# Expert tokens turned by the DMA: two half-precision parts scattered in place of fp32 rows, in a fused attention and mixture-of-experts kernel

## The chip, the cores and the metric

The kernel runs on one core of one Trainium2 chip. The metric is device time in microseconds, the median of the runs. One execution is taken with the hardware profiler; all durations and rows below come from it. TensorE is called PE here, VectorE DVE, ScalarE ACT, GpSimd POOL, and SyncE, which only issues DMAs, SP.

## The reference

x has 8 batches of 512 tokens of 256 numbers. First comes linear attention with 16 heads, then a residual and a layer norm (the result is called x1), then a mixture of experts with 16 routed experts (4 per token, chosen from 2 of 4 groups) and a shared one, again with residual and layer norm. In short:

```
q, k = elu(x@Wq+bq)+1, elu(x@Wk+bk)+1;  v = x@Wv+bv
attn = q @ (k^T v) per head;  gate = sigmoid(x@Wg+bg)
x1 = layernorm(x + gate*attn @ Wo + bo)
scores = softmax(x1 @ gate_w.T);  4 of 16 experts per token, weights c = their scores
y = sum over experts e of c[t,e] * (silu(x1@w1[e]) * (x1@w3[e])) @ w2[e]
z = silu(x1@ws1)*(x1@ws3) @ ws2
out = layernorm(x1 + y + z)
```

## The kernel before

Everything is computed to nearly fp32 accuracy from 16-bit parts: a number is split into `hi` (fp16) and `lo` (the rest, as bf16), and a product is three matmuls, hi*hi, hi*lo and lo*hi (`product`, line 1147).

**Attention batches.** Eight batches run as a software pipeline over PE, ACT and DVE. In `batch(b)` the attention of batch b is computed while x1 of batch b - 1 is normalised (ACT, `normalize_x1`, line 507, in place in `x_all`), turned by PE (`transpose_x`), split (`x1t_hi` and `x1t_lo`), routed (`routing_head`, `routing_tail`), and while the tokens of b - 2 get slots (`assign_slots`): a slot is a row in `expert_in0` or `expert_in1`, DRAM tensors in which each expert has a region. Expert weights are loaded and split in passing (`load_stage`, `split_hi`, `split_lo`). POOL scatters the fp32 rows of x1 (1 KB each) into the slots by indirect DMA, 4 per 128 tokens (`dispatch`, line 433). SP fills the spare rows with zeros, 512 KB at a time (`fill_spare`, line 290), and later the end of each expert's region (`fill_end`, line 294).

**Waves and pairs.** The experts work in two waves of four batches. A wave has 48 pairs; a pair is two tiles of 128 slots, 256 slots of one expert, so there are 96. For pair g:

- SP reads its row number from `pair_row` and loads 256 rows, 256 KB, into one of four buffers `xs` (`load_xs`, line 325), when `xs_transposed` says that the buffer is free.
- PE turns them by four fp32 transposes (`transpose_xs`, line 1334) into `t_bank`, two pairs ahead of use. ACT copies to fp16 (`xst_hi`, line 613), DVE subtracts to bf16 (`xst_lo`, line 1023).
- PE waits for `xst_lo_ready`, does 12 `up` matmuls (`up_pair`), ACT takes silu of one half (line 634), DVE multiplies by the other (line 1036), ACT casts (line 642), DVE subtracts (line 1044), and PE does 6 `down` matmuls (`down_pair`) after the `up` of pair g + 2. ACT copies the result out of PSUM (`ys_copy`) and SP stores it in `expert_out` (`store_ys`).
- PE reads the expert's number from `pair_chunk` into a register for each pair (`chunk_of`).

The order on each engine is written out by hand. On SP it is `group`, line 340: for each pair the load of pair g + 4, in groups 7 to 10 of wave 0 a `fill_end` for wave 1, and the store of pair g - 3. Beside the pairs of wave 0 POOL scatters the tokens of wave 1, tied to `h_ready`, and DVE plans wave 1; beside the pairs of wave 1 POOL gathers the results of wave 0 (`gather`, line 443) and DVE adds them to x1 + z in `x_all` (`combine`, line 1048), which `add_shared` (line 995) has made. After the last pair come the shared experts of the last batches, the gathers of wave 1, the sums, the last norm and the stores.

The fp32 x1 stays in `x_all` all the time; `add_shared(n)` waits until the scatters of batch n have read it.

Code that the change touches, with the line numbers of the profile:

Of the kernel before, what the change touches and what calls it, by code (L numbers as in the profile page):

```python
# [32 lines left out]
def attention_and_experts(nc: bass.Bass, x, Wq, bq, Wk, bk, Wv, bv, Wg, bg, Wo, bo,  # L33
# [34 lines left out]
    xs_dram = [nc.dram_tensor(f"expert_in{w}", (SLOTS, D), F32, kind="Internal").ap() for w in range(WAVES)]  # L68
    ys_dram = [nc.dram_tensor(f"expert_out{w}", (NPAIR * PAIR, D), F32, kind="Internal").ap() for w in range(WAVES)]

    with ExitStack() as ctx:
# [10 lines left out]
        x_all = sb("x_all", [P, NB, TT, D])  # L82
        x_in = sb("x_in", [P, TT, D])
# [10 lines left out]
        zeros = wa_flat[:, 0:FILL_ROWS * D // P]  # L94
        end_zeros = wa_flat[:, 0:PAIR * D // P].rearrange("p (t d) -> p t d", d=D)
# [77 lines left out]
        xsT_hi = [sb(f"xsT_hi{i}", [P, KC, 2 * P], HI) for i in range(3)]  # L173
        xsT_lo = [sb(f"xsT_lo{i}", [P, KC, 2 * P], LO) for i in range(3)]
# [13 lines left out]
        xsT_hi.append(wa_hi[:, 1, 2 * PAIR:].rearrange("p (c n) -> p c n", c=KC))  # L188
        xsT_lo.append(wa_lo[:, 1, 2 * PAIR:].rearrange("p (c n) -> p c n", c=KC))
# [3 lines left out]
        a_pair = bias_heads[:, :, :].rearrange(flat)  # L193

# [41 lines left out]
        xs_transposed, xst_hi_ready, xst_lo_ready = sem("xs_transposed"), sem("xst_hi_ready"), sem("xst_lo_ready")  # L236
# [23 lines left out]
        def _(sp):  # L260
# [37 lines left out]

            def next_x(b):
                sp.wait_ge(x_biased, b)  # L300
                load_x(b)
# [11 lines left out]
            next_x(3)  # L313
            next_stage(2)
            for b in range(2, 5):
# [35 lines left out]
            with sp.Fori(0, E) as i:  # L351
                fill_end(0, i)
            sp.wait_ge(rows_ready, 1)
# [1108 lines left out]
```

## Time and profile before

| what | value |
|---|---|
| runs | 2824.31, 711.1 and 706.73 us, median 711.1 |
| profiled execution | 709.35 us |
| its span | 707.6 us |
| mean granted PE clock | 0.907 of full |
| PE busy | 528.9 us, 75% |
| DVE busy | 427.3 us, 60% |
| ACT busy | 300.9 us, 43% |
| POOL busy | 288.4 us, 41% |
| DMA moved | 118.63 MB, mean 168 GB/s |

The span runs from the first to the last instruction; some 2 us lie around it. Matmul records overlap (a matmul's 0.27 us of record begins 0.11 us after the last one's), so PE's busy time doesn't show it at its peak.

### The profile page before, as it was taken

Reading aid. Unit: us, or ns where it says so; the run is one execution under the profiler, and the core shown is the slowest. Engines: PE = TensorE matmul, PEld = TensorE weight load, DVE = VectorE, ACT = ScalarE, POOL = GpSimd, SP = SyncE. Lnnn points to the kernel's source line nnn. Section 1 sums busy time; section 2 is a strip of 40 time slices with the busy share of each in tenths; the row PEclk is TensorE's granted clock in tenths of the full one; section 3 lists DMA queues with packets and bytes.
Section 4 is the critical chain, followed back from the end, with each engine's and each line's share of the span. In section 5 each row is a group of like instructions: output and inputs, shape, how many; then the busy total and the mean of one; then the engine's idle time right before and its main releaser. Section 6 shows DMA issues by size and latency. Waiting matters only on the chain.

```text
span 707.6 us, 13463 instructions
## 1 busy us (share of the span) xinstructions
PE 528.9 (75%) x3532; PEld 362.2 (51%) x3555; DVE 427.3 (60%) x1200; ACT 300.9 (43%) x659; POOL 288.4 (41%) x334
## 2 busy tenths in 40 slices
PE   1999886989897698788887789688888779756300
PEld 1445443645544367666665568466666666423200
DVE  3447783776764866665763345466757556645584
ACT  2545562526523434545645456354645445111000
POOL 1000136456537403554553001535436251775664
PEclk9999998899999899999999999899999889887655
DMA  7022527285542304767777676677767653332332
GB/s 214 1 74 76 183 82 263 82 306 216 191 159 78 101 9 130 231 229 232 245 242 257 223 230 204 182 230 221 240 204 237 210 179 129 105 120 67 120 109 99
DMA packets 64091, 118.63 MB, mean 168 GB/s; under 512 B 9760, under 2 KB 23088, under 8 KB 64048
## 3 DMA queue, kind: packets, MB, share of 16 engines
q1 hardware_dynamic: 51216, 84.55, 36.7%
q0 software_dynamic: 12288, 33.57, 15.0%
q8 instruction: 19, 0.31, 0.2%
q14 instruction: 24, 0.20, 0.1%
q10 hardware_dynamic: 544, 0.00, 0.0%
HBM read 55.17 MB, written 62.91 MB: 167 GB/s over the span
## 4 chain that ended last, share of the span: by engine, by line
PE 34%; DVE 20%; issue 16%; SPq 8%; ACT 6%; another core or an unknown queue 6%; POOL 5%; DMA 4%; ACTq 0%; DVEq 0%; POOLq 0%
PE t L1340 4%; PE h_even L1149 3%; PE h_even L1151 3%; PE h_odd L1151 3%; PE h_even L1150 3%; PE h_odd L1149 3%; PE h_odd L1150 2%; DVE x_all L1055 2%; SPq L327 2%; PE y L1186 2%; DVE bn L691 2%; PE y L1367 1%; PE y L1373 1%; ACT x_all L510 1%
## 5 line engine op out<-in xcount | busy, mean ns | idle before, releaser
L440 POOL DMA_INDIRECT expert_in<-x_all,slots x128 | 131.6, 1028 | 116.3 <-PE h_odd L1151 44.4
L1340 PE MATMUL t<-ident,kv 128*128 128x128 f32 x384 | 62.5, 287 | 21.5 <-DMA kv<-expert_in 15.4
L452 POOL DMA_INDIRECT wa_stage<-expert_out,result_of x64 | 62.5, 977 | 28.3 <-issue 18.4
L452 POOL DMA_INDIRECT q_fm<-expert_out,result_of x32 | 32.2, 1006 | 95.8 <-DMA expert_out<-q_exp 65.6
L1044 DVE TENSOR_TENSOR wa_lo<-bias_heads,wa_hi 128x256 bf16<-128x256 f32 x96 | 40.4, 421 | 42.8 <-ACT wa_hi L642 34.8
L426 POOL TENSOR_SCALAR neg_mean<-mv 128x4 f32<-128x4 f32 x16 | 4.6, 291 | 148.7 <-DVE mv L699 148.6
L1340 PEld LDWEIGHTS t<-ident,kv 128*128 128x128 f32 x384 | 46.3, 148 | 31.5 <-DMA kv<-expert_in 13.1
L1025 DVE TENSOR_TENSOR xsT_lo<-t,xsT_hi 128x512 bf16<-128x512 f32 x72 | 49.4, 687 | 15.5 <-ACT xsT_hi L617 9.0
L1149 PE MATMUL h_even<-xsT_hi,we_hi 128*128 128x256 f16 x192 | 55.7, 290 | 2.7 <-issue 1.2
L1151 PE MATMUL h_even<-xsT_hi,we_lo 128*128 128x256 f16 x192 | 55.6, 290 | 2.2 <-issue 2.1
L1150 PE MATMUL h_even<-xsT_lo,we_hi 128*128 128x256 bf16 x192 | 55.8, 291 | 0.5 <-issue 0.5
L617 ACT ACTIVATE xsT_hi<-t 128x512 f16<-128x512 f32 x72 | 42.1, 587 | 20.2 <-PE t L1340 15.8
L1367 PE MATMUL y<-we_hi,wa_hi 128*128 x96 | 27.2, 284 | 28.9 <-issue 17.2
L642 ACT ACTIVATE wa_hi<-bias_heads 128x256 f16<-128x256 f32 x96 | 39.7, 413 | 16.9 <-DVE bias_heads L1036 13.9
L1036 DVE TENSOR_TENSOR bias_heads<-h_even,kv_heads 128x256 f32<-128x256 f32 x48 | 20.0, 418 | 37.6 <-ACT kv_heads L634 35.7
L1036 DVE TENSOR_TENSOR bias_heads<-h_odd,kv_heads 128x256 f32<-128x256 f32 x48 | 20.1, 420 | 35.8 <-ACT kv_heads L634 35.6
L1186 PE MATMUL y<-wo_sb,gated 128*128 128x256 f32 x128 | 33.3, 419 | 9.0 <-DVE gated L686 9.0
L452 POOL DMA_INDIRECT gate<-expert_out,result_of x32 | 30.7, 960 | 22.3 <-PE h_even L1151 13.4
L634 ACT ACTIVATE kv_heads<-h_odd 128x256 f32<-128x256 f32 x48 | 18.3, 381 | 46.4 <-remote 24.3
L634 ACT ACTIVATE kv_heads<-h_even 128x256 f32<-128x256 f32 x48 | 18.2, 379 | 45.3 <-PE h_odd L1151 16.4
L529 ACT ACTIVATE kv<-h_even 128x256 f32<-128x256 f32 x32 | 12.3, 386 | 58.9 <-PE h_even L1151 52.8
L624 ACT ACTIVATE k_exp<-y 128x512 f32<-128x512 f32 x48 | 28.7, 597 | 18.2 <-PE y L1373 12.1
(222 smaller groups left out, 1535.2 us busy)
## 6 DMA issues: line engine op xcount, KB each, us to landing
kv<-expert_in SPq DMA_DIRECT2D x96, 256.0 KB
expert_out<-k_exp SPq DMA_DIRECT2D x48, 256.0 KB
expert_out<-q_exp SPq DMA_DIRECT2D x48, 256.0 KB
expert_in<-wa_stage SPq DMA_DIRECT2D x16, 512.0 KB
expert_in<-wa_stage SPq DMA_DIRECT2D x32, 256.0 KB
stage<-in_L_ffn_w SPq DMA_DIRECT2D x48, 128.0 KB
x_in<-in_L_attn_x SPq DMA_DIRECT2D x8, 512.0 KB
out<-gated SPq DMA_DIRECT2D x8, 512.0 KB
```

The lines of the kernel that those rows point to most:

```text
L440: pool.indirect_dma_start(xs_dram[b // WB], bass.IndirectOffsetOnAxis(ap=slots[:, b, t, j:j + 1], axis=0), x_all[:, b, t, :], None).then_i ...
L452: pool.indirect_dma_start(y_got[i][:, j, :], None, ys_dram[w], bass.IndirectOffsetOnAxis(ap=result_of[:, b, t, j:j + 1], axis=0)).then_inc ...
L617: act.activation(xsT_hi[r][:, :, :], t_bank[r % 2][:, :].rearrange("p (c n) -> p c n", c=KC), ACT.Copy).then_inc(xst_hi_ready, 1)
L642: act.activation(aT_hi[r % 2][:, :], a_pair, ACT.Copy).then_inc(at_hi_ready, 1)
L1025: dve.tensor_tensor(xsT_lo[r][:, :, :], t_bank[r % 2][:, :].rearrange("p (c n) -> p c n", c=KC), xsT_hi[r][:, :, :], ALU.subtract).then_in ...
L1036: dve.tensor_tensor(a_pair, h_banks[r % 2][0][:, 2 * P:], s_pair, ALU.mult).then_inc(pair_a_ready, 1)
L1044: dve.tensor_tensor(aT_lo[r % 2][:, :], a_pair, aT_hi[r % 2][:, :], ALU.subtract).then_inc(at_lo_ready, 1)
L1149: pe.matmul(dst, sta_hi, mov_hi, start=start, stop=False)
L1150: pe.matmul(dst, sta_hi, mov_lo, start=False, stop=False)
L1151: return pe.matmul(dst, sta_lo, mov_hi, start=False, stop=stop)
L1186: last = pe.matmul(y_bank[h][:, (t % 2) * D:(t % 2 + 1) * D], gated[:, c, t * P:(t + 1) * P], wo_sb[:, c, :], start=c == 0, stop=c == KC - 1)
L1340: last = pe.transpose(t_bank[r % 2][:, c * 2 * P + i * P:c * 2 * P + (i + 1) * P], xs[r][:, i, c * P:(c + 1) * P], ident[:, :])
```

## The change

x1 now has its own SBUF tile `x1` for one batch. ACT normalises from `x_all` into it; then ACT casts it to fp16 and DVE subtracts to bf16, both into the space of batch b in `x_all` (`x_split`: 256 columns of hi, 256 of lo, 1 KB a row as before). POOL scatters those rows. SP stores the fp32 tile in DRAM (`x1_rows`), and loads it back into `x_all[b]` when the scatters of b are done; `add_shared` waits for that. `normalize_x1` waits for the store and the split of the batch before it, since `x1` is a single tile.

For a pair SP issues one transposing DMA, 256 rows by 512 two-byte columns, into `xsT`, which holds hi and lo, turned, as `up_pair` reads them. The four PE transposes, `xst_hi` and `xst_lo` are gone. The load waits for `h_ready`, that is for the `up` matmuls of the pair whose buffer it takes. The tokens are now in the order of the rows, where before a partition held rows 2p and 2p + 1; so the cast and the subtraction ahead of `down` read `a_pair` with every second column (`a_by_line`).

The diff, cut:

```diff
-    xs_dram = [nc.dram_tensor(f"expert_in{w}", (SLOTS, D), F32, kind="Internal").ap() for w in range(WAVES)]
+    xs_dram = [nc.dram_tensor(f"expert_in{w}", (SLOTS, 2 * D), HI, kind="Internal").ap() for w in range(WAVES)]
+    x1_dram = nc.dram_tensor("x1_rows", (NB, S, D), F32, kind="Internal").ap()
...
+        x_split = x_all[:, :, :, :].bitcast(HI)
+        x1 = sb("x1", [P, TT, D])
...
-        xs = [kv[:, r, 0:2 * D].rearrange("p (t d) -> p t d", t=2) for r in range(RING)]
+        kv_flat = kv[:, :, :].rearrange(flat)
+        xsT = [kv_flat[:, r * 2 * D:(r + 1) * 2 * D].bitcast(HI).rearrange("p (k n) -> p k n", k=2 * KC) for r in range(RING)]
+        xsT_hi = [xt[:, 0:KC, :] for xt in xsT]
+        xsT_lo = [xt[:, KC:, :].bitcast(LO) for xt in xsT]
...
+        a_by_line = a_pair.rearrange("p (n t) -> p t n", t=2)
... SP
+            def store_x1(b):
+                sp.wait_ge(x1_ready, b + 1)
+                sp.dma_start(x1_dram[b].rearrange("(p t) d -> p t d", p=P), x1[:, :, :]).then_inc(x1_stored, 16)
+
+            def reload_x1(b):
+                sp.wait_ge(dispatched[b], 16 * TT * TOP_K)
+                sp.wait_ge(x1_stored, 16 * (b + 1))
+                sp.dma_start(x_all[:, b, :, :], x1_dram[b].rearrange("(p t) d -> p t d", p=P)).then_inc(x1_back[b], 16)
...
             next_x(3)
+            store_x1(0)
...
                 for i in range(4 * (b - 2), 4 * (b - 1)):
                     fill_spare(i)
                 next_x(b + 2)
+                store_x1(b - 1)
                 next_stage(2 * b)
             next_x(NB - 1)
             for i in range(12, WAVES * FILLS):
                 fill_spare(i)
+            store_x1(4)
...
                 if not first:
-                    sp.wait_ge(xs_transposed, NPAIR * w + p - RING + 1)
-                sp.dma_start(xs[r][:, :, :], rows_of(xs_dram[w], row)).then_inc(xs_loaded[r], 16)
+                    sp.wait_ge(h_ready, NPAIR * w + p - RING + 1)
+                sp.dma_start_transpose(xsT[r], xs_dram[w][bass.ds(row, PAIR), :]).then_inc(xs_loaded[r], 16)
...
             with sp.Fori(0, E) as i:
                 fill_end(0, i)
+            store_x1(5)
+            reload_x1(0)
+            store_x1(6)
+            for b in range(1, EARLY):
+                reload_x1(b)
+            store_x1(NB - 1)
             sp.wait_ge(rows_ready, 1)
...
+            reload_x1(EARLY)
             group(1, 5)
             store_out(0)
             for q in range(6, 9):
                 group(1, q)
+                reload_x1(q - 2)
             store_out(1)
             for q in range(9, last):
                 group(1, q)
+                if q == 9:
+                    reload_x1(NB - 1)
... POOL, dispatch
-                        pool.wait_ge(x1_ready, b + 1)
+                        pool.wait_ge(x1_lo_ready, b + 1)
...
-                                            x_all[:, b, t, :], None).then_inc(dispatched[b], 16)
+                                            x_split[:, b, t, :], None).then_inc(dispatched[b], 16)
... ACT
             def normalize_x1(b):
                 act.wait_ge(rstd_ready, b + 1)
+                if late(b, 1):
+                    act.wait_ge(x1_lo_ready, b)
+                    act.wait_ge(x1_stored, 16 * b)
                 for t in range(TT):
-                    last = act.activation(x_all[:, b, t, :], x_all[:, b, t, :], ACT.Identity, bias=shift[:, t:t + 1],
+                    last = act.activation(x1[:, t, :], x_all[:, b, t, :], ACT.Identity, bias=shift[:, t:t + 1],
...
+            def x1_hi(b):
+                act.wait_ge(x1_ready, b + 1)
+                act.activation(x_split[:, b, :, 0:D], x1[:, :, :], ACT.Copy).then_inc(x1_hi_ready, 1)
... at the end of ACT's batch(b), and after shared(2) for the last one
+                if prev:
+                    x1_hi(b - 1)
...
-            def xst_hi(g, r):
...
             def pair(g, r, group):
-                if ahead:
-                    xst_hi(g + 2, (r + 2) % RING)
...
-                act.activation(aT_hi[r % 2][:, :], a_pair, ACT.Copy).then_inc(at_hi_ready, 1)
+                act.activation(aT_hi[r % 2].rearrange("p (t n) -> p t n", t=2), a_by_line, ACT.Copy).then_inc(at_hi_ready, 1)
... DVE
+            def x1_lo(b):
+                dve.wait_ge(x1_hi_ready, b + 1)
+                dve.tensor_tensor(x_split[:, b, :, D:].bitcast(LO), x1[:, :, :], x_split[:, b, :, 0:D],
+                                  ALU.subtract).then_inc(x1_lo_ready, 1)
...
                 if prev:
                     routing_head(b - 1)
+                    x1_lo(b - 1)
                 if prev2:
                     assign_slots(b - 2, t_bank[1])
...
-                dve.wait_ge(dispatched[n], 16 * TT * TOP_K)
+                dve.wait_ge(x1_back[n], 16)
                 dve.wait_ge(down_done, n + 1)
... the last batch
             shared_hidden(2)
+            x1_lo(NB - 1)
             routing_head(NB - 1)
...
-            def xst_lo(g, r):
...
-                dve.tensor_tensor(aT_lo[r % 2][:, :], a_pair, aT_hi[r % 2][:, :], ALU.subtract).then_inc(at_lo_ready, 1)
+                by_line = [aT[r % 2].rearrange("p (t n) -> p t n", t=2) for aT in (aT_lo, aT_hi)]
+                dve.tensor_tensor(by_line[0], a_by_line, by_line[1], ALU.subtract).then_inc(at_lo_ready, 1)
... PE
-                    transpose_x(x_all[:, b - 1, :, :], x1_transposed)
+                    transpose_x(x1, x1_transposed)
...
-            def transpose_xs(g, r, use):
...
+                pe.wait_ge(xs_loaded[r], 16 * use)
                 if late(g, 2):
                     pe.wait_ge(pair_a_ready, g - 1)
...
-                    pe.wait_ge(xst_lo_ready, g + 1)
-                    if not (last and i >= 2 * RING - 2):
-                        transpose_xs(g + 2, (r + 2) % RING, q + 1 + (i + 2) // RING)
-                    up_pair(g, r, chunks[i])
+                    up_pair(g, r, chunks[i], q + 1 + i // RING)
```

## Rows read from the trace of the kernel before

**Rows 1.** Busy us (instructions) of PE, PEld, DVE, ACT, POOL; PE clock, DMA share, GB/s.
```profile
120.00:180.00 60.00, 50.19 (x270) 29.67 (x273) 44.33 (x156) 28.33 (x67) 34.29 (x35) 0.91 0.55 189
240.00:268.00 28.00, 20.41 (x154) 14.21 (x156) 21.04 (x87) 12.37 (x20) 5.76 (x8) 0.88 0.13 42
268.00:356.00 88.00, 73.66 (x616) 60.72 (x617) 53.86 (x152) 46.53 (x107) 43.36 (x44) 0.98 0.68 220
356.00:418.00 62.00, 47.81 (x373) 37.03 (x372) 29.06 (x58) 32.41 (x72) 15.46 (x17) 0.94 0.71 239
...
450.00:594.00 144.00, 119.70 (x934) 94.65 (x934) 95.65 (x244) 75.06 (x173) 59.98 (x68) 0.93 0.67 208
594.00:708.00 114.00, 47.60 (x232) 25.47 (x232) 65.54 (x167) 12.57 (x22) 71.35 (x84) 0.71 0.34 106
```

**Rows 2.** Timeline of PE, 467 to 472 us: start, duration, engine, line, operation.
```profile
467.02 0.60 PE L1340 MATMUL t<-ident,kv 128*128 128x128 f32 x4
467.45 0.27 PE L1149 MATMUL h_odd<-wa_hi,we_hi 128*128 128x256 f16 x1
467.56 0.27 PE L1150 MATMUL h_odd<-wa_lo,we_hi 128*128 128x256 bf16 x1
...
469.42 0.60 PE L1340 MATMUL t<-ident,kv 128*128 128x128 f32 x4
...
471.82 0.60 PE L1340 MATMUL t<-ident,kv 128*128 128x128 f32 x4
```

**Rows 3.** The page's costliest groups: busy us, mean ns | idle before, releaser.
```profile
L1340 PE MATMUL t<-ident,kv 128*128 128x128 f32 x384 | 62.5, 287 | 21.5 <-DMA kv<-expert_in 15.4
...
L1025 DVE TENSOR_TENSOR xsT_lo<-t,xsT_hi 128x512 bf16<-128x512 f32 x72 | 49.4, 687 | 15.5 <-ACT xsT_hi L617 9.0
...
L617 ACT ACTIVATE xsT_hi<-t 128x512 f16<-128x512 f32 x72 | 42.1, 587 | 20.2 <-PE t L1340 15.8
...
L642 ACT ACTIVATE wa_hi<-bias_heads 128x256 f16<-128x256 f32 x96 | 39.7, 413 | 16.9 <-DVE bias_heads L1036 13.9
L1036 DVE TENSOR_TENSOR bias_heads<-h_even,kv_heads 128x256 f32<-128x256 f32 x48 | 20.0, 418 | 37.6 <-ACT kv_heads L634 35.7
```

**Rows 4.** Waits from 268 to 594 us: total us, times, longest.
```profile
DVE bias_heads L1036 <- ACT kv_heads L634: 71.3, 37, 7.7
...
PEld y L1367 <- issue: 42.7, 51, 2.3
ACT kv_heads L634 <- remote: 39.1, 14, 8.0
```

**Rows 5.** Chain that ended last, 388 to 418 us: start, us, what.
```profile
398.11 0.36 SPq L330
399.84 0.33 SPq L334
...
414.22 0.36 SPq L330
```

**Rows 6.** Timeline of the SP queue, 60 to 235 us.
```profile
80.62 2.96 SPq L292 DMA_DIRECT2D expert_in<-wa_stage  x4
...
143.73 4.52 SPq L292 DMA_DIRECT2D expert_in<-wa_stage  x4
```

**Rows 7.** Chain that ended last, 400 to 600 us: start, us, what.
```profile
418.53 3.08 DMA kv<-expert_in
...
441.18 8.51 another core or an unknown queue
...
553.49 3.60 DMA kv<-expert_in
```

**Rows 8.** Groups of DVE and of ACT from 60 to 240 us, as in rows 3.
```profile
L913 DVE SCALAR_TENSOR_TENSOR kv<-k_exp,kv 128x1024 f32<-128x1024 f32 x6 | 7.4, 1225 | 0.0
...
L516 ACT ACTIVATE we_hi<-stage 128x768 f32 (+1 forms) x7 | 5.9, 843 | 30.3 <-DMA stage<-in_L_ffn_w 24.0 <-issue 6.3
```

**Rows 9.** Timeline of POOL after the last pair.
```profile
598.35 0.94 POOL L452 DMA_INDIRECT q_fm<-expert_out,result_of  x1 [18.66 <-DMA expert_out<-q_exp]
599.60 1.36 POOL L452 DMA_INDIRECT q_fm<-expert_out,result_of  x1 [0.30 <-issue]
```

More of the change, by code:

```diff
@@ L625, in ys_copy, with pair @@
                                ACT.Copy).then_inc(ys_copied, 1)
-            def pair(g, r, group, ahead=True):
-                if ahead:
-                    xst_hi(g + 2, (r + 2) % RING)
+            def pair(g, r, group):
                 act.wait_ge(h_ready, g + 1)
@@ L641, in pair, with group @@
                     act.wait_ge(ys_ready, g - 1)
-                act.activation(aT_hi[r % 2][:, :], a_pair, ACT.Copy).then_inc(at_hi_ready, 1)
-            def group(q, last=False):
+                act.activation(aT_hi[r % 2].rearrange("p (t n) -> p t n", t=2), a_by_line, ACT.Copy).then_inc(at_hi_ready, 1)
+            def group(q):
                 for r in range(RING):
-                    pair(RING * q + r, r, q, not (last and r >= 2))
+                    pair(RING * q + r, r, q)
             all_groups = WAVES * GROUPS_OF_PAIRS
@@ L658, in _ @@
             group(all_groups - 2)
-            group(all_groups - 1, last=True)
+            group(all_groups - 1)
             for r in range(2, RING):
@@ L1021, in _, with pair @@
             add_shared(2)
-            def xst_lo(g, r):
-                dve.wait_ge(xst_hi_ready, g + 1)
-                dve.tensor_tensor(xsT_lo[r][:, :, :], t_bank[r % 2][:, :].rearrange("p (c n) -> p c n", c=KC),
-                                  xsT_hi[r][:, :, :], ALU.subtract).then_inc(xst_lo_ready, 1)
-            def pair(g, r, ahead=True, add=None, norm=None, whole=True, part=None):
-                if ahead:
-                    xst_lo(g + 2, (r + 2) % RING)
+            def pair(g, r, add=None, norm=None, whole=True, part=None):
                 dve.wait_ge(pair_silu_ready, g + 1)
@@ L1073, in final_norm, with group @@
                     last.then_inc(out_ready, 1)
-            def group(q, b=None, tiles=(), norm=None, whole=True, parts=(), last=False):
+            def group(q, b=None, tiles=(), norm=None, whole=True, parts=()):
                 for r in range(RING):
                     add = [(b, i // TOP_K, i % TOP_K) for i in tiles[r]] if tiles else None
-                    pair(RING * q + r, r, not (last and r >= 2), add, norm, whole,
+                    pair(RING * q + r, r, add, norm, whole,
                          parts[r] if r < len(parts) else None)
             q1 = GROUPS_OF_PAIRS
-            xst_lo(0, 0)
-            xst_lo(1, 1)
             assign_slots(NB - 1, last_count_bank)
@@ L1108, in _ @@
             group(q1 + 1 + 3 * EARLY, EARLY, halves[0], whole=False)
-            group(q1 + 2 + 3 * EARLY, EARLY, halves[1], norm=EARLY - 1, whole=False, last=True)
+            group(q1 + 2 + 3 * EARLY, EARLY, halves[1], norm=EARLY - 1, whole=False)
             tiles = [(b, t) for b in range(WB, NB) for t in range(TT)]
@@ L1332, in _, with up_pair @@
             down(2)
-            def transpose_xs(g, r, use):
-                pe.wait_ge(xs_loaded[r], 16 * use)
-                for c in range(KC):
-                    for i in range(2):
-                        last = pe.transpose(t_bank[r % 2][:, c * 2 * P + i * P:c * 2 * P + (i + 1) * P],
-                                            xs[r][:, i, c * P:(c + 1) * P], ident[:, :])
-                last.then_inc(xs_transposed, 1)
             def chunk_of(g):
                 return pe.value_load(pair_chunk[0:1, g, :], min_val=SHARED, max_val=NCH - 1)
-            def up_pair(g, r, chunk):
+            def up_pair(g, r, chunk, use):
+                pe.wait_ge(xs_loaded[r], 16 * use)
                 if late(g, 2):
```

27 lines of the change are left out of this document (8 added, 19 removed).

## Prediction

> **What bounds the kernel now.** I read the windows first, because the work has three stages with different limits. Eight attention batches and the first shared experts run up to about 268 us; the 96 expert pairs run from 268 to 594; gathers and last sums run to 707.6. The pairs take 326 us, 3.40 us each [rows 1] (the transposes of line 1340 are 384, four to a pair [rows 3]). The change acts on this stage.
>
> The PE timeline gives the floor that PE sets there. From one group of four transposes to the next it is 2.40 us (467.02 to 469.42 to 471.82) [rows 2]: 0.44 us of fp32 transposes, twelve `up` and six `down` matmuls at 0.109 us each, 1.96 us. So PE could do a pair in 2.40 us and takes 3.40; a full microsecond of each pair is stall. The stage has three more engines in a tight ring. For each pair ACT casts the turned tokens to fp16 (line 617, 0.587 us), DVE takes the rest to bf16 (line 1025, 0.687 us), and only then may PE go on; ACT and DVE also have the silu, the product and its split (lines 634, 1036, 642, 1044) [rows 3]. The waits say the same: DVE waits 71 us for ACT's silu, ACT 39 us for something outside the engines, PE's weight loads 43 us for their own sequencer [rows 4]. No engine is full; the delays add because each waits for the next.
>
> In two places it is another resource. Between 356 and 418 us the chain lies on the SP queue, where the 16 end fills of wave 1 stand between the loads: from the load at 398.11 to that at 414.22 there are five pairs, 3.22 us each, whatever PE does [rows 5]. And the DMA engines are busy 0.68, 0.71 and 0.67 of the three long windows [rows 1]: 0.68 of 326 us over 96 pairs is 2.3 us of all engines per pair. They move 324 GB/s per full share (220 / 0.68), so the 256 KB load of a pair is 0.81 us of the 2.3, and its store, scatters, fills and gathers the other 1.5.
>
> **What goes.** (1) Four transposes a pair: 0.44 us of PE, floor 2.40 to 1.96. (2) Line 617: 72 + 24 instructions of 0.587 us on ACT. (3) Line 1025: 96 of 0.687 us on DVE. (The rows give 72 of each; the others carry the alias name of the fourth ring buffer.) With (2) and (3) goes the wait of PE on DVE on ACT on PE; what is left is silu, product, cast, subtract, all of the size of lines 642 and 1036 at 0.41 to 0.42 us [rows 3], together 1.7 us, beside which PE has the next `up` and a `down`, 1.96 us. That chain fits, barely.
>
> **What comes to the pairs.** (4) The load becomes one transposing DMA of 256 rows by 512 two-byte columns, the same 256 KB. No row of before shows such a DMA. Its DMA time is bounded below by the copy, 0.81 us (a gain is excluded: the bytes are the same), and not bounded above by any row; the nearest rows are 1 KB-row gathers in the tail, which move 106 / 0.34 = 312 GB/s [rows 1], hardly slower than the loads. I take 1.3 times the copy, 1.05 us, since pieces get smaller, and keep three times for the range. Per pair the DMA engines then need 1.5 + 1.05 = 2.55 us.
>
> The Trainium skill ("DMA: Bandwidth & Descriptors", Bandwidth) gives 261 GB/s for one measured transposing kernel; as an estimate 256 KB is then 1.0 us, and the sum would be the same within 4 us. No row here shows it.
>
> (5) SP's hold for issuing it: a plain load holds 0.36 us [rows 5]. The nearest rows of heavier issues are the 512 KB fills of line 292, four in 2.96 to 4.52 us, 0.74 to 1.13 each [rows 6], so 0.4 to 0.8 more; the low end is nothing. I take 0.5 more. Queued behind it on SP are the store of the pair and the next load. Without the fill (1.37 us of SP lie between the end of the load at 398.47 and the store at 399.84 [rows 5], some 1.2 of them the fill's) SP needs 3.22 - 1.2 + 0.5 = 2.5 us a pair: level with the DMA engines.
>
> (6) The load of pair g + 4 now waits for `up` of g instead of for its transposes, which ran two pairs ahead of `up`; the data is due at `up` of g + 4, so the lead is three pairs, about 8 us, where it was four. Loads on the chain took 3.08 and 3.60 us from issue to use [rows 7]. Covered, unless the turned load takes over twice that. (7) Casting with every second column read (`a_by_line`): same element count, from 0 to +0.1 us, off the path; nothing.
>
> **The sum over the pairs.** The 16 fill pairs are SP's: 3.22 + 0.5 = 3.72 us, +8 us together. The other 80 now take (326 - 51.5) / 80 = 3.43 us. New floors: PE 1.96, SP 2.5, DMA 2.55. Today 1.03 us of stall lie on a floor of 2.40. Some stalls stay: 8.51 us at the change of waves in which all engines wait for an unseen queue [rows 7], short ones of the same kind, and the DMA queue is never evenly loaded (0.71 was its best long window). I take 2.9 us, between 2.55 (all stalls gone, DMA at a share of 1.0) and 3.43 (nothing gained): 80 x -0.53 = -42 us. Together -34 us.
>
> **Batches.** Each gets x1's fp16 cast on ACT and its bf16 rest on DVE, both 128x1024. DVE's own 128x1024 operation takes 1.23 us, ACT's 128x768 cast 0.84 us, so 1.1 for 1024 [rows 8]. ACT is busy 28 of the 60 us from 120 to 180 [rows 1] and waits there anyway: hidden. DVE, 44 of 60 busy, stands between PE's stages; half hidden, +0.6 us in each of 8, +5 us. Its bounds are 0 and 8 x 2.3 = 18 us. The x1 stores are 512 KB, 1.6 us of DMA each, and stand on SP behind the fills and before the next weights; the DMA is loosely loaded there. At the end of the batches (240 to 268 us, DMA share 0.13 [rows 1]) cast and rest of the last batch come to the DVE chain and the first two lines 617 and 1025 leave it: 1.1 + 1.2 - 1.3 = +1, and the reload of x1(0) before the first shared sum is hidden by that share. SP can now issue the first transposing load only behind the store of the last x1, near 245 us, still over 20 us ahead of use. In the pair stage the five later reloads of 512 KB add 8 us of DMA time to 326: in the 2.9.
>
> **Tail.** After 594 us GpSimd gathers 64 times at 1.25 us, 80 us, and the sums follow [rows 9]. Nothing of it changes: 0.
>
> Sum: 709.35 (the profiled execution; span 707.6, the median of the runs is 711.1, 0.25% above, so I leave the base) - 34 + 6 = 681; forecast **680 us**.
>
> **Rivals.** *A. All slack is given back.* ACT and DVE no longer stall PE, and the transposing load costs what a copy does. Pairs at 2.4 us: 80 x -1.03 = -82, fills +2, batches +5: 634 us. For it: 2.40 us stretches exist wherever nothing waits [rows 2]. Against: it needs the DMA engines at 0.96, above any window.
>
> *B. The stalls are not the transposes'.* The microsecond comes from queue waits, sequencer waits (43 us [rows 4]) and uneven DMA, which stay; PE's 0.44 us is taken up by them. 3.3 us a pair: -10, +8, +5: 712 us, no change. For it: ACT's largest waits are for nothing on the chip's engines. Against: DVE and ACT each lose a quarter to a third of their work in the ring.
>
> *C. The turned load is the new bound (slower).* Its place is the DMA queue of SP, where the next stores and loads stand behind it; its price is three times the copy, 2.4 us, since it writes in small pieces across partitions. Then DMA needs 1.5 + 2.4 = 3.9 us a pair at full share: 96 x 3.9 = 374 us, +48, with the batches 763 us. It decides from where 1.5 + load exceeds 3.4 us, a load above 1.9 us, 2.3 times the copy. For it: the share is 0.68 already. Against: nothing but that the bytes are the same.
>
> *D. The load runs square by square.* The pair's tile is eight squares of 128x128, done one after another in over 1.2 us each, so that a pair takes about 10 us and everything else hides beneath it: 709 + 96 x 10 - 326 = 1340 us. No row speaks for it; one row against, that a whole plain load lands within 3.1 to 3.6 us [rows 7]. The Trainium skill ("VectorE: DVE Perf Modes", The three transpose paths) speaks against this change in this way: 1309 ns for one 128x128 through the DMA, 390 ns on TensorE; read as a rate, as an estimate, that is 10.5 us a pair. This kernel's own TensorE does an fp32 square in 0.11 us [rows 2], so the page's times look like latencies of a single one, which is why D is small.
>
> **Numbers.** Forecast 0.41, A 0.15, B 0.19, C 0.19, D 0.06. A measurement of this kernel tells about 2% from no change, 14 us. The forecast's own range (650 to 705) lies mostly below 697, so faster is 0.15 + 0.37 = 0.53 rounded up; within 2% is B and the forecast's slow edge, 0.22; slower is C and D, 0.25. The range goes from 630, just under A, to 768, just over C, and leaves D out.
>
> **What would show it.** Right: pairs (from `up` to `up`) near 2.9 us, about 3.7 with fills; no lines 617 and 1025; DMA share 0.8 or more in the pair stage; GpSimd's tail as long as before. A: pairs of 2.4 us and PE over 0.8 busy. B: the same waits at `y` and silu. C: PE's first `up` matmul waits on the turned load in most pairs, share near 1. Wrong altogether if the batches grow by over 18 us, or if the reload of x1 holds DVE near 260 us.

## The result, and the profile after

The changed kernel takes 727.4 us (median of ten runs), before 709.3 us on the same chip: ratio 1.026, interval 1.022 to 1.031. It is slower by 18 us; the forecast was 30 us less. The profiled execution spans 720.7 us. Some executions of a kernel fall in a slower state of the chip, so ratios and intervals here compare the fast ones alone, while medians are of all runs.

The page of the changed kernel, its busy lines, the DMA slices and the DMA queues:

```profile
PE 490.4 (68%) x3148; PEld 316.9 (44%) x3171; DVE 377.4 (52%) x1112; ACT 259.3 (36%) x571; POOL 290.7 (40%) x334
...
DMA  6023529276464142888896767879899995332432
...
DMA packets 153944, 126.99 MB, mean 176 GB/s; under 512 B 109856, under 2 KB 123184, under 8 KB 153904
...
q1 hardware_dynamic: 141072, 92.95, 46.7%
...
PE 23%; SPq 21%; issue 19%; DVE 18%; DMA 5%; ACT 5%; another core or an unknown queue 5%; POOL 3%; DVEq 0%; ACTq 0%; POOLq 0%
```

PE, DVE and ACT are all less busy than before (528.9, 427.3 and 300.9 us), by 38, 50 and 42 us. The work left the engines as the change says, and the time rose. Three lines tell where to look: SP's queue has 21% of the chain that ended last (8% before), the second-largest share after PE; the DMA slices read 8 and 9; and there are 110,000 packets under 512 bytes where there were 9,760.

Windows (columns as in rows 1):

```profile
300.00:356.00 56.00, 38.49 (x316) 28.43 (x315) 25.20 (x73) 21.83 (x52) 29.14 (x29) 1.00 0.84 228
356.00:418.00 62.00, 40.63 (x291) 27.96 (x289) 17.08 (x38) 19.22 (x48) 20.04 (x20) 0.92 0.79 220
...
500.00:550.00 50.00, 36.32 (x288) 27.39 (x288) 25.33 (x77) 20.36 (x48) 23.10 (x29) 0.97 0.99 246
550.00:594.00 44.00, 28.98 (x235) 21.50 (x234) 20.30 (x60) 15.16 (x36) 22.87 (x26) 0.99 1.12 267
```

In these windows of the pair stage the DMA share is 0.79 to 1.12, where it was 0.67 to 0.71 [rows 1], at 220 to 267 GB/s, where it was 208 to 239: more DMA time per byte. (The view gives shares above 1, so a share near 1 alone doesn't show that the engines are full; it is read against the same view of another run, and m1 below bears on it.)

The stage edges come from ACT's silu, one per pair (line 634 before, 661 after). The instruction view of that line gives start times of the first and last. Before:

```profile
L634 ACT ACTIVATE kv_heads<-h_even x48: 374/379/384, 272.2 to 588.2; 128x256 f32<-128x256 f32 x48
L634 ACT ACTIVATE kv_heads<-h_odd x48: 374/383/386, 274.0 to 590.2; 128x256 f32<-128x256 f32 x48
```

After:

```profile
L661 ACT ACTIVATE kv_heads<-h_even x48: 361/377/384, 281.1 to 601.3; 128x256 f32<-128x256 f32 x48
L661 ACT ACTIVATE kv_heads<-h_odd x48: 356/382/384, 282.9 to 603.3; 128x256 f32<-128x256 f32 x48
```

The pairs ran from 272.2 to 590.2, 318.0 us, and now from 281.1 to 603.3, 322.2 us. So in these two executions 9 us were lost ahead of the pairs, 4 us in them, and nothing behind (117.4 us each); together that is 13 of the 18 us by which the medians differ. The pairs by stretch, from silu to silu in the ACT timeline, in us per pair (pairs counted from 0, so 27-47 are the 20 intervals from the silu of pair 27 to that of pair 47):

| kernel | first silu, us | pairs 0-27 | 27-47 (fills on SP) | 47-57 (change of waves) | 57-95 | last silu, us |
|---|---|---|---|---|---|---|
| before | 272.2 | 3.14 | 3.53 | 3.69 | 3.30 | 590.2 |
| after | 281.1 | 2.95 | 4.00 | 4.35 | 3.14 | 603.3 |

In the two long stretches pairs gained 0.16 to 0.19 us; where SP also issues the fills they lost 0.47, and at the change of waves 0.66. The chain of the changed kernel from 396 to 424 us shows it:

```profile
401.58 1.24 SPq L346
...
403.66 0.34 SPq L301
404.19 0.33 SPq L350
...
406.16 1.26 SPq L346
...
414.56 1.24 SPq L346
...
422.64 1.25 SPq L346
```

Line 346 is the turned load, 301 the fill, 350 the store. Five pairs from 401.58 to 422.64, 4.21 us each; [rows 5] had 3.22 with the load at 0.36 us. The hold of 1.25 us per load is nearly the whole difference. PE itself waits for the turned load to land ahead of 30 `up` parts, 35.7 us in all; before, its transposes waited for the plain one 14 times, 15.4 us, and their weight loads 7 times, 13.1 us. And ACT, in whose waits before no store stands among the long ones, now waits for stores to land (waits from 270 to 620 us: total us, times, longest):

```profile
PEld y L1382 <- issue: 74.4, 73, 8.5
...
ACT k_exp L653 <- DMA expert_out<-k_exp: 40.3, 18, 3.9
ACT q_exp L653 <- DMA expert_out<-q_exp: 39.6, 17, 4.6
...
PE h_even L1173 <- DMA kv<-expert_in: 23.8, 16, 4.1
...
PE h_odd L1173 <- DMA kv<-expert_in: 11.9, 14, 1.3
```

### The profile page after: what moved, and what is told of

It is laid out like the page before. It is cut to its first block, busy times and chain, and to the rows that moved or that the text cites. A ratio compares the mean times of both kernels' runs of the same rounds, so it can differ in the third digit from the quotient of the medians.

```text
span 720.7 us, 12254 instructions
## 1 busy us (share of the span) xinstructions
PE 490.4 (68%) x3148; PEld 316.9 (44%) x3171; DVE 377.4 (52%) x1112; ACT 259.3 (36%) x571; POOL 290.7 (40%) x334
## 2 busy tenths in 40 slices
DMA packets 153944, 126.99 MB, mean 176 GB/s; under 512 B 109856, under 2 KB 123184, under 8 KB 153904
## 3 DMA queue, kind: packets, MB, share of 16 engines
q1 hardware_dynamic: 141072, 92.95, 46.7%
q0 software_dynamic: 12288, 33.57, 15.2%
## 4 chain that ended last, share of the span: by engine, by line
PE 23%; SPq 21%; issue 19%; DVE 18%; DMA 5%; ACT 5%; another core or an unknown queue 5%; POOL 3%; DVEq 0%; ACTq 0%; POOLq 0%
SPq L346 9%; SPq L343 4%; PE y L1210 4%; SPq L350 3%; PE h_even L1173 3%; PE h_even L1175 3%; DVE x_all L1081 2%; PE h_even L1174 2%; PE h_odd L1175 2%; PE h_odd L1173 2%; PE h_odd L1174 1%; DVE we_lo L739 1%; SPq L300 1%; DMA expert_out<-q_exp 1%
## 5 line engine op out<-in xcount | busy, mean ns | idle before, releaser
L1173 PE MATMUL h_even<-kv,we_hi 128*128 128x256 f16 x192 | 54.9, 286 | 27.9 <-DMA kv<-expert_in 23.8
L1173 PE MATMUL h_odd<-kv,we_hi 128*128 128x256 f16 x192 | 55.2, 288 | 17.8 <-DMA kv<-expert_in 11.9
L1174 PE MATMUL h_even<-kv,we_hi 128*128 128x256 bf16 x192 | 54.8, 286 | 1.0 <-issue 1.0
L1175 PE MATMUL h_even<-kv,we_lo 128*128 128x256 f16 x192 | 55.0, 286 | 0.0
L1175 PE MATMUL h_odd<-kv,we_lo 128*128 128x256 f16 x192 | 54.8, 285 | 0.2 <-issue 0.2
L1174 PE MATMUL h_odd<-kv,we_hi 128*128 128x256 bf16 x192 | 54.9, 286 | 0.0
L653 ACT ACTIVATE q_exp<-y 128x512 f32<-128x512 f32 x48 | 28.6, 596 | 61.8 <-DMA expert_out<-q_exp 39.6
L669 ACT ACTIVATE wa_hi<-bias_heads 128x256 f16<-128x256 f32 x96 | 41.0, 427 | 17.7 <-DVE bias_heads L1061 14.6
L1210 PEld LDWEIGHTS y<-wo_sb,gated 128*128 128x128 f32 x128 | 29.3, 234 | 31.8 <-DVE gated L716 26.4
L1382 PEld LDWEIGHTS y<-we_hi,wa_hi 128*128 128x128 f16 x96 | 9.4, 98 | 75.1 <-issue 74.4
L1173 PEld LDWEIGHTS h_even<-kv,we_hi 128*128 x192 | 19.4, 101 | 37.6 <-issue 34.5
```

Of the source, the lines that this page charges most:

```text
L653: act.activation(ys[r][:, :, :], y_bank[r % 2][:, :].rearrange("p (t d) -> p t d", t=2), ACT.Copy).then_inc(ys_copied, 1)
L669: act.activation(aT_hi[r % 2].rearrange("p (t n) -> p t n", t=2), a_by_line, ACT.Copy).then_inc(at_hi_ready, 1)
L1173: pe.matmul(dst, sta_hi, mov_hi, start=start, stop=False)
L1174: pe.matmul(dst, sta_hi, mov_lo, start=False, stop=False)
L1175: return pe.matmul(dst, sta_lo, mov_hi, start=False, stop=stop)
L1210: last = pe.matmul(y_bank[h][:, (t % 2) * D:(t % 2 + 1) * D], gated[:, c, t * P:(t + 1) * P], wo_sb[:, c, :], start=c == 0, stop=c == KC - 1)
```

## The experiments

Kernels that were compared ran on one chip with runs of the kernel before. There, before took 709.5 us for e1 to e3, 701.2 for e4 to e7, 700.5 for e8 to e11 and 700.7 for e12 to e15. I compare ratios to before; times of a stretch differ from chip to chip by about as much as these medians do (1.3%), and the rows of before and after are from executions at the level of 709. The changed kernel itself is 1.026.

### The turned load taken away, and measured alone

**e1_plain_load.** The changed kernel with a plain copy of the same bytes.

```diff
-                sp.dma_start_transpose(xsT[r], xs_dram[w][bass.ds(row, PAIR), :]).then_inc(xs_loaded[r], 16)
+                sp.dma_start(xsT[r].rearrange("p (t h) n -> p t (h n)", t=2), rows_of(xs_dram[w], row)).then_inc(xs_loaded[r], 16)
```

> As the changed kernel, but the load of a pair is a plain copy of the same 256 KB; the tokens are not turned (that step is left out), everything else stays. Theory T (the transposing DMA is what paces the pairs): pairs fall from 3.4 to 2.5 us, so the time falls by 70 to 90 us, to 640 to 660 us. Rival R (the stalls are those of the ring of PE, ACT and DVE, or of queue and sequencer waits, and stay when the load is cheap): 705 to 727 us.

Measured: 702.0 us, ratio 0.986 (0.981 to 0.991). Between the two ranges, near R's: the turned load costs some 4% (28 us), but even with a copy in its place the change is worth only 7 us by the medians, 10 by the ratio. The granted clock of its profiled execution is 0.898 and that of the changed kernel 0.899, so the clock is not the difference. The pair stage goes from 286.9 to 586.7, 299.8 us, against 318.0 before. All that the change takes off PE, ACT and DVE in the pairs is worth 18 us. Theory T has the sign of the turned load right and its size three times too large; what R says holds for most of the stall.

**e2_plain_sp_held.** e1 with two more register loads on SP ahead of each load.

```diff
+                for _ in range(2):
+                    sp.value_load(pair_row[0:1, NPAIR * w + p, :], min_val=0, max_val=SLOTS - PAIR)
```

> As e1_plain_load, with two more register loads on SP ahead of each load, about 0.45 us each, so that SP is held 0.9 us longer per pair, as the transposing issue (1.25 us against 0.36) holds it, while the DMA engines do a plain copy. If SP's hold is the price: within 15 us of the changed kernel's 727. If the work on the DMA engines is: within 10 us of e1_plain_load. If both count: between, and the two distances give the shares.

Measured: 772.3 us, ratio 1.086 (1.081 to 1.091), outside all that was written. In the fill stretch pairs go from 3.23 us (e1) to 4.57, by 1.34 us, and SP's own instructions give the hold directly: from the first of the two added register loads to the old one it is 1.56 us in the median of the 96 pairs, and not 0.9. The run can't be used to divide the turned load's price as planned, because the hold was not matched. It shows something else: over the 95 intervals the stage grows from 299.8 to 373.0 us, 0.77 per pair, about half of every microsecond put on SP. SP stands near the critical path in all pairs, not in the 16 with fills alone. At that rate 0.9 us more per load would be an estimated 42 us (0.49 x 0.9 x 96), more than the 28 that the turned load costs. So SP's hold could carry the whole price; that the cost grows in proportion is not shown.

**m1_loads_alone.** A kernel that only loads and stores, in the six phases of the expectation.

> A kernel of its own, no part of the reference is computed: on SP 24 plain loads of 256 KB back to back, 24 transposing ones, 24 plain loads each with a 256 KB store, 24 transposing ones each with a store, then 8 of each kind one at a time. Theory T: a plain load takes 0.8 us, a transposing one at least 1.25 us of SP and over 1.5 us of the DMA engines; with a store 1.6 against 2.4 us or more. One at a time: 3 us plain, 5 us or more turned. Rival R: within 20% of each other in all phases but for SP's hold.

Its windows (no PE columns but the clock; busy of DVE and POOL, clock, DMA share, GB/s), in the order plain, turned, plain with stores, turned with stores, plain one at a time, turned one at a time:

```profile
21.00:40.50 19.50, 0.00 (x0) 0.00 (x0) 1.00 0.91 323
40.70:75.20 34.50, 0.00 (x0) 0.00 (x0) 1.00 0.98 182
75.30:109.90 34.60, 0.00 (x0) 0.00 (x0) 1.00 0.97 364
110.00:158.90 48.90, 0.00 (x0) 0.00 (x0) 1.00 1.11 257
159.40:180.40 21.00, 0.00 (x0) 0.00 (x0) 1.00 0.38 100
180.40:206.80 26.40, 0.00 (x0) 0.00 (x0) 1.00 0.41 79
```

24 loads take 19.5 us plain, 0.81 us each, and 34.5 turned, 1.44 us each: 323 against 182 GB/s at DMA shares of 0.91 and 0.98. With a store beside each, 1.44 against 2.04 us; one at a time, to its end, 2.63 against 3.30 us, where theory T had 5 or more. The instruction view of the two lines gives SP's hold (ns min/median/max):

```profile
L36 SPq DMA_TRANSPOSE buf<-rows x56: 1227/1300/1478, 40.7 to 203.6; - x56
```

```profile
L32 SPq DMA_DIRECT2D buf<-rows x56: 327/447/717, 21.0 to 177.7; - x56
```

But 1.44 us is not the DMA engines' price. SP's timeline for the first two phases:

```profile
20.99 12.06 SPq L32 DMA_DIRECT2D buf<-rows  x24
40.67 32.31 SPq L36 DMA_TRANSPOSE buf<-rows  x24
```

SP issues the plain loads in 12.06 us and they land until 40.6, later and later: the first 2.7 us after its issue, the last 8.0 us. There the engines are behind. The turned ones keep SP issuing without a pause for 32.31 of the 34.5 us, one per 1.35 us, and the time to landing stays flat, 3.6 to 3.9 us for the first five and 3.6 to 4.0 for the last six:

```profile
L36 SPq DMA_TRANSPOSE buf<-rows x6: 1292/1304/1307, 64.9 to 71.7; - x6
DMA to landing us min/median/max: 3.6/3.8/4.0
```

The engines kept up with all that SP gave them. The same holds beside stores, one load and one store per 1.98 us (1.30 and 0.58 us of hold and the gaps), at a share of 1.11 and with the last turned load landing 3.35 us after its issue. So a turned load holds SP for 0.9 us more and lands 0.7 us later; of the DMA engines it takes more than the copy, by the share, but at most 1.35 us. How much it would take if SP were faster, m1 doesn't tell, and rival R, "but for SP's hold", is not refuted. Nothing done square by square in series is to be seen.

### The order on SP and the register load of PE

**e4_store_first.** In `group`, and in the same way at the change of waves:

```diff
-                    load_xs(w, RING * (q + 1) + r, r)
-                    if fill is not None:
-                        fill_end(1, fill + r)
                     if r == RING - 1 or not first:
                         store_ys(w, RING * q + r - 3, (r + 1) % RING)
+                    load_xs(w, RING * (q + 1) + r, r)
+                    if fill is not None:
+                        fill_end(1, fill + r)
```

> As the changed kernel, but on SP the store of pair g - 3 goes ahead of the load of pair g + 4, whose wait is now for the up matmuls of g. Theory S (the later wait of the load holds back the store, and ACT then waits for the store to land, 80 us in all): ACT's waits for the stores fall below 30 us and the time by 10 to 25 us, to 702 to 717. Rival T (SP's 1.25 us and the 1.44 us of the DMA engines per turned load set the pace wherever the store stands): 722 to 730 us.

Measured: 722.8 us, ratio to the median before 1.031; no interval was formed. The four runs go from 714.7 to 729.5 us, ratios 1.019 to 1.040; theory S's 702 to 717 on a base of 709.5 are 0.99 to 1.011. ACT's large waits for the stores are gone from the list of waits, and the time isn't better. The waits of ACT were a symptom: others grew in their place, PE's weight loads at `h_even` for their own sequencer from 34.5 to 47.7 us and ACT's silu for an unseen queue from 27.6 to 41.7. Theory S falls.

**e5_plain_store_first.** The same order in e1.

> The same order, with the plain copy of e1_plain_load (tokens not turned, that step is left out). Theory S: 15 to 40 us less than e1's 702. Rival P (PE's own sequencer, 70 us of its weight loads' waits, sets the pace of e1): within 8 us of e1.

Measured: 692.2 us, ratio 0.982 (0.971 to 0.992), e1 had 0.986. The same within the intervals, and S, which asked for 15 us or more, fails here too.

**e6_plain_fixed_expert.** e5 with one expert for all pairs.

```diff
-                return pe.value_load(pair_chunk[0:1, g, :], min_val=SHARED, max_val=NCH - 1)
+                return SHARED
```

> As e5_plain_store_first, and all pairs use the weights of expert 0, so PE reads no register for a pair (the choice of the expert is left out). Rival P (the register load stands between up and down on PE's sequencer and shows since the transposes no longer cover it): 30 to 70 us less than e5. If it is hidden, or other queue waits take its place: within 10 us of e5.

Measured: 667.0 us, ratio 0.954 (0.949 to 0.958), 2.8% below e5, 20 us (25 by the medians), less than P foresaw. The wait of PE's weight loads at `y` for their own sequencer falls from 67.5 us in e5 to 10.4. About 0.2 us of a pair is this register load, together with the weight addresses that are taken from it; the changed kernel has it as the kernel before had it.

**e13_chunk_ahead.** e8 (below) with PE's register load ahead of `up_pair`.

```diff
-                    up_pair(g, r, chunks[i], q + 1 + i // RING)
                     if i < 2 * RING - 1:
                         chunks.append(chunk_of(g + 1))
+                    up_pair(g, r, chunks[i], q + 1 + i // RING)
```

> As e8_fills_on_act, but PE reads the register with the expert of pair g + 1 ahead of the up matmuls of g and not between up and down. If its place between them is what shows (e6 gained 25 us by leaving the load out): 8 to 20 us less than e8, ratio 0.972 to 0.988. If it costs the same anywhere on PE's sequencer: within 4 us of e8.

Measured: 700.5 us, ratio 0.998 (0.993 to 1.003), e8 0.999. The same; its place doesn't matter.

### The batches

**e3_no_dram_trip.** The changed kernel without `store_x1`, `reload_x1` and the waits for them.

```diff
-                    act.wait_ge(x1_stored, 16 * b)
-            store_x1(0)
...
-                dve.wait_ge(x1_back[n], 16)
+                dve.wait_ge(dispatched[n], 16 * TT * TOP_K)
```

> As the changed kernel, without the stores of x1 to DRAM and the reloads, so that the fp32 x1 is missing from the last sum (left out); split, cast and scatter stay. If the trip, its place on SP and the wait for it made the batches 10 us longer: 712 to 717 us. If it is the cast and the subtraction on ACT and DVE and the wait for the single x1 tile: 724 to 727 us.

Measured: 723.6 us, ratio 1.015 (1.007 to 1.022), against 1.026 (1.022 to 1.031). By ratios the trip costs 8 us, with intervals that just overlap; by the medians 4 us. In the profiled execution the first silu starts at 284.4 us, no earlier than with the trip (281.1).

**e7_lo_after_gate.** DVE's subtraction moved.

```diff
                 if prev:
                     apply_gate(b - 1, prev2)
                 if prev2:
+                    x1_lo(b - 2)
...
                     routing_head(b - 1)
-                    x1_lo(b - 1)
```

> As the changed kernel, but DVE's subtraction for x1's lo part of batch b - 2 comes after the gate of batch b - 1 and not ahead of it. If that subtraction, 1.2 us ahead of the gate on which PE's project_out waits, made the batches 9 us longer: the first pair comes 4 to 9 us earlier and the time falls to 718 to 723. If the 9 us are from elsewhere (casts on ACT, single x1 tile, other traffic): within 3 us of 727.

Measured: 717.8 us where before is 701.2, ratio 1.028 (1.022 to 1.034). No gain; the place of the subtraction isn't what costs. PE's waits for the gate in the batches fall (at line 1210, from 23.0 us to 15.2), and the first silu comes at 279.8 us against 281.1, not the 4 to 9 us earlier.

**e10_batches_only.** The kernel before with the batches of the changed one; the core of the edit:

```diff
-                    last = act.activation(x_all[:, b, t, :], x_all[:, b, t, :], ACT.Identity, bias=shift[:, t:t + 1],
+                    last = act.activation(x1[:, t, :], x_all[:, b, t, :], ACT.Identity, bias=shift[:, t:t + 1],
...
+                    x1_hi(b - 1)
...
+                    x1_lo(b - 1)
...
+            store_x1(0)
...
+            reload_x1(EARLY)
```

Four of the small `xsT` buffers lie in `x1` here, for want of space, so ACT also waits for the last store and the last subtraction of x1 before its first cast of a pair; the changed kernel has no such wait.

> The kernel before with the batches of the changed one: x1 tile, both halves cast and subtracted into x_all, scattered, the DRAM trip and its waits; pairs as before, so their fp32 transposes turn rows that hold the two halves (what is computed of them is left without meaning). If the batches alone cost what the first pair's start shows (272 to 281 us and more): 719 to 724 us on a chip where before is 709.5, ratio 1.013 to 1.02. Rival: they cost under 5 us and the pairs are the loss: ratio below 1.007.

Measured: 709.9 us, ratio 1.017 (1.006 to 1.027). The first silu starts at 283.1 (272.2 before), and the pairs keep their pace (3.07, 3.46, 3.61 and 3.22 us in the four stretches, on the quicker chip). The batches cost 12 us, with 4 to 19 in the interval.

**e12_batches_no_trip.** The same without the DRAM trip.

> As e10_batches_only (ratio 1.017), without the stores of x1 to DRAM and the reloads (the fp32 x1 is missing from the last sum, and the pairs work on rows without meaning as there). If the trip and its waits are the 12 us: ratio 0.998 to 1.006. If the cast on ACT, the subtraction on DVE and the single x1 tile are: 1.012 or more.

Measured: 707.3 us, ratio 1.006 (1.001 to 1.011). By the ratios the trip would be some 8 of the 12 us, as in e3; but the two intervals overlap (1.006 to 1.011), and by the medians e12 is only 2.6 us below e10. The traces speak against it. The last gate of the batches (first and last start of the line) in before, in e10 and in e12:

```profile
L686 DVE SCALAR_TENSOR_TENSOR gated<-gate,y x16: 677/680/689, 37.6 to 228.6; 128x512 f32<-128x512 f32 x16
L733 DVE SCALAR_TENSOR_TENSOR gated<-gate,y x16: 677/680/687, 38.6 to 238.8; 128x512 f32<-128x512 f32 x16
L718 DVE SCALAR_TENSOR_TENSOR gated<-gate,y x16: 678/680/689, 39.6 to 238.7; 128x512 f32<-128x512 f32 x16
```

With the trip and without it the gate is 10 us later than before, the first silu comes at 283.1 and 281.4, the pairs take 310.6 and 311.3 us and the tail 111.7 and 110.8. PE waits for that gate 22.4 us from 60 to 285 us in e10 and 22.6 in e12, 9.0 in before. So in the traces the delay belongs to what e12 keeps, the cast, the subtraction and the single tile, and nothing of the trip is to be seen. No run takes one of these three away.

### The fills taken off SP

**e8_fills_on_act.** The 16 `fill_end` of wave 1 go to ACT's queue, one after each of pairs 8 to 23.

```diff
-                group(0, 2 * q2 + 1, fill=E + 2 * RING * (q2 - 3))
-                group(0, 2 * q2 + 2, fill=E + 2 * RING * (q2 - 3) + RING)
+                group(0, 2 * q2 + 1)
+                group(0, 2 * q2 + 2)
...
+            def fill_end_1(i):
+                row = act.value_load(fill_row[0:1, E + i, :], min_val=0, max_val=SLOTS - PAIR)
+                act.dma_start(xs_dram[1][bass.ds(row, PAIR), :].rearrange("(p t) d -> p t d", p=P),
+                              end_zeros).then_inc(zero_filled[1], 16)
```

> As the changed kernel, but the 16 end fills of wave 1 are issued by ACT beside pairs 8 to 23 and no longer by SP beside pairs 28 to 43. Theory Q (SP paces the pairs where the turned load, 1.25 us, meets the fill, 1.2 us: 4.0 us a pair in that stretch, 3.5 before): pairs 28 to 48 fall to 3.0 to 3.3 us and the time by 12 to 22 us against the changed kernel (ratio to before 0.995 to 1.01). Rival: the DMA engines pace that stretch, pairs stay near 3.8 us, ratio 1.02 or more.

Measured: 701.4 us, ratio 0.999 (0.994 to 1.005). 2.7% below the changed kernel, 19 us, as theory Q says. Pairs 27 to 47 fall from 4.00 to 2.85 us, while pairs 0 to 27, beside which ACT now fills, rise from 2.95 to 3.14. The chain of this kernel in that stretch still lies on SP:

```profile
384.57 1.26 SPq L346
...
386.03 0.42 SPq L350
...
386.60 0.27 SPq L343
386.90 0.16 SPq L343
...
387.32 1.28 SPq L346
```

Load, store and the register load of the next row take 2.75 us: SP's own floor for a pair, even without fills; the prediction put it at 2.5.

**e9_before_fills_on_act** and **e14_before_fills_again.** The same move in the kernel before; e14 is the kernel of e9 in more rounds.

> The kernel before with the same move of the 16 fills to ACT. Theory Q: pairs 28 to 48 fall from 3.5 to 3.1 us, time 5 to 10 us below before. Rival: ACT, which stands in the ring there, is held and the gain is lost: within 4 us.

> e9_before_fills_on_act once more, in five rounds: ratio 0.985 to 0.993 if its gain is real, 0.997 to 1.003 if not.

Measured: ratios 0.988 (0.974 to 1.002) and 0.982 (0.975 to 0.990), 690.0 us against 700.7 in the second, where the interval lies wholly below 1. It is the fastest kernel of the study that computes all, 1.8% faster than before, and owes nothing to the change. Of the 19 us that the move gave in e8, then, some 12 were there to be had in the old kernel.

**e11_three_together.** The changed kernel with e8, e4 and e7 in one.

> The changed kernel with the fills on ACT, the store ahead of the load, and the lo subtraction after the gate. If the first is all that counts: as e8. If they add: 3 to 8 us less than e8. It beats before if the ratio is under 0.99.

Measured: 700.9 us, ratio 1.000 (0.993 to 1.006). As e8; it doesn't beat before.

**e15_no_dma_turn.** e8 with plain copies.

> As e8_fills_on_act, with plain copies in place of turned loads (tokens not turned, that step is left out). With the fills off SP, the turned load still costs if the DMA engines or SP pace the other pairs: 8 to 15 us less than e8, ratio 0.978 to 0.988. If its whole price was the stretch with the fills: within 4 us of e8.

Measured: 684.3 us, ratio 0.974 (0.966 to 0.982), 2.5% below e8, 17 us, slightly more than the 8 to 15 expected. With the fills off SP the turned load still costs: pairs 57 to 95 take 3.03 us in e8 and 2.98 here, 27 to 47 take 2.85 and 2.65, 47 to 57 4.36 and 3.83, 0 to 27 3.14 and 2.93. PE's waits for the load to land fall from 17.7 us to 2.4.

## Why the prediction was wrong, step by step

**The gain of 42 us over the 80 pairs was not there.** This is the step that failed most. It laid 1.03 us of stall per pair on a PE floor of 2.40 us and let half of it go with the transposes and lines 617 and 1025. In the changed kernel the 75 intervals outside the fill stretch take 242.2 us, before 247.3: 5 us of gain. e1 has the same removal without the turned load, and gains 18 us over all 96 pairs, 0.2 each. So rival B was right of the stalls: they mostly stay when that work goes. e6 shows 20 us to be PE's register load; e2 shows SP near the path everywhere. What makes the rest, among it the bunching of pairs (silus 1.2 to 1.5 us apart, then one after 4 to 6), was not found.

**SP's hold, a term of the sum, was mis-sized.** It was taken 0.5 us above a plain issue and is 0.9 above (1.25 against 0.36). The 16 fill pairs were to take 3.72 us and take 4.0 to 4.2. From silu to silu the stretch lost 9 us (20 intervals, 0.47 each), near the 8 forecast; by the chain, 4.21 against 3.22 us, it would be 16. e8 shows the stretch to be SP's: out of SP's hands, 19 us. For the other pairs the term was not added to the path at all, as SP's 2.5 us stood below the 2.9 taken; with the measured hold and gaps SP's round is 2.75 us even in e8, and e15 shows that the turned load costs 17 us there with no fill on SP.

**DMA time: open.** 1.05 us was taken per turned load. The queue's packets took 46.7% of 720.7 us, before 36.7% of 707.6, 77 us more; less 26 us for the sixteen x1 transfers at the prediction's 1.6 us each, that is an estimated 0.53 us a load above the copy's 0.81, so some 1.3 us. But no run shows that this time sets the pace: m1 ran at shares of 0.98 and 1.11 without falling behind, and there SP's issue was the limit. Whether the 28 us come from SP's hold, from the later landing or from the DMA engines was not separated; e2, which was to do it, missed its match.

The Trainium skill ("DMA: Bandwidth & Descriptors", Latency and other measured facts) gives 261 GB/s for one kernel with a non-contiguous middle dimension, and about 350 to 400 for contiguous data. m1's 182 GB/s neither confirms nor refutes it for the engines, since SP issued no faster; from this one queue, 256 KB at a time, it was not reached.

**The batches.** +6 forecast, +12 by e10, inside the 18 that would have been wrong altogether. The +5 was DVE's subtraction taken as half hidden, 0.6 us in each of 8 batches. The gate comes 10 us late in e10 and in e12 alike, as much as eight subtractions of 1.22 us with nothing hidden; that it is the subtraction is not shown, since moving it behind the gate (e7) brought only 1.3 us, and cast and single tile were never taken away. The x1 stores and reloads were costed at nothing; the ratios of e3 and e12 would give them 8 us, the medians 3 to 4 and the traces nothing.

**The tail.** 0 forecast, 0 measured. (In the chances, 0.15 + 0.37 is 0.52 and not 0.53; nothing hangs on it.)

**The later load (step 6).** Its wait did hold the stores back: ACT waited 80 us for them. Moving the stores ahead removed the waits but not the time (e4, e5), so for the stores costing it at nothing came out right. For the load itself "covered" did not hold: PE waited for it ahead of 30 `up` parts, 35.7 us (15.1 in e1, with the same lead and a copy). No run gave the load its fourth pair of lead back, so what the shorter lead costs by itself is not shown.

**Of the rivals**, C has the right sign and a price too high; in m1 a turned load takes at most 1.35 us of the DMA engines, below C's decision point of 1.9. C's own sign, PE waiting for the load in most pairs, came in 30 of 96. In the text C was put down to the DMA engines alone; the SP hold, priced in step 5, was not carried into it. So C's direction came out for a reason that it hadn't given, as far as the reason is known. D is refuted: 3.30 us to land one pair's load is not 10. The Trainium skill's 1309 ns for a 128x128 square ("VectorE: DVE Perf Modes", The three transpose paths) is not a rate here: eight squares, one load, go through every 1.35 us.

The account by ratios, in us on a base of 709: batches +12; work taken off PE, ACT and DVE in the pairs -22 (e1 is 10 us under before although it has the batches' 12; its profile shows -18); turned load against a copy +28 or +29, of which 17 or 18 remain when the fills are elsewhere (e15 against e8). Together +19, as measured; but the last two terms are differences between e1 and its neighbours, so the sum closes by construction and is no check. The split between the first two has the width of e10's interval, 4 to 19 us.

## What to carry to other kernels

Before a step is moved from an engine to a DMA, work out what the DMA's own sequencer needs per round, issue by issue, with the new kind's hold measured alone; here SP had 3.2 us of work in a 3.2 us round beside the fills, and a load that held it 0.9 us longer cost more than 1.7 us off three engines gave. To measure a DMA's own price, look whether the time to landing grows; where it stays flat, the issue is the limit and the DMA engines are not. A stall per round above the floor of one engine is not that engine's to give back: take away the work in a test (as e1 does) before counting on half of it. And when the chain shows a queue for a whole stretch, moving its rare issues to another queue can be the better change: it made the old kernel 1.8% faster in twenty lines.

## What the runs showed of the hardware

- A transposing DMA of 256 rows by 512 two-byte columns holds SP for 1.25 to 1.30 us, a plain one of the same bytes for 0.35 when the queue is free. Back to back from SP they move 182 against 323 GB/s; for the turned ones the limit was SP's issue, one per 1.35 us (m1). One at a time they take 3.30 against 2.63 us.
- The DMA share of the view reaches 1.11 in m1 while landings keep up, so 1 is not the mark of full engines.
- In the trace the turned load's packets are small: (109856 - 9760) / 96 = 1043 more under 512 bytes for each load.
- A register load from SBUF is dear on SP: two of them took 1.56 us in the median and added 1.34 us to a pair in the fill stretch (e2 against e1).
- On PE such a load, with the weight addresses taken from it, costs 0.2 us of a pair in net, though twelve matmuls stand ahead of it in PE's order (e6); moved ahead of them it costs the same (e13).
